# The third block's attention in two slots less: sums issued once their inputs are there, three reciprocals in one slot

## The chip, the cores and the metric

The kernel runs on one core of a Trainium2 chip. The metric is the device time of one execution in microseconds. The core has a matrix engine (PE), a vector engine (DVE), an engine for activations and copies (ACT), a general engine (POOL) and an engine that issues transfers (SP). Each runs its own queue of instructions in order, and they are tied together by semaphores.

## What is computed

64 images become 64 tokens each of 64 features, 4096 tokens in all. Four blocks follow, each an attention part and a mixture of experts, all in fp32. The change touches the attention of the third block (index 2 in the code):

```
def _L2_attn_ref(x, time_w, time_mix_k, time_mix_v, time_mix_r, Wk, Wv, Wr, Wo):
    ...
    xx = jnp.pad(x, ((0, 0), (1, 0), (0, 0)))[:, :-1]
    xk = x * time_mix_k + xx * (1.0 - time_mix_k)
    xv = x * time_mix_v + xx * (1.0 - time_mix_v)
    xr = x * time_mix_r + xx * (1.0 - time_mix_r)
    k = jnp.exp(jnp.clip(xk @ Wk, -60.0, 30.0))
    v = xv @ Wv
    r = xr @ Wr
    sum_k = jnp.cumsum(k, axis=1)
    kv = k * v
    ...
    W = jnp.where(d >= 0, time_w[jnp.clip(maxlen - 1 - d, 0, maxlen - 1)], 0.0)
    wkv = jnp.einsum('tu,buc->btc', W, kv)
    rwkv = jax.nn.sigmoid(r) * wkv / sum_k
    return rwkv @ Wo
...
h = h + _L1_attn_ref(_layernorm(h, axis=-1), ...)
h = h + _L1_ffn_ref(_layernorm(h, axis=-1), ...)
h = h + _L2_attn_ref(_layernorm(h, axis=-1), ...)
h = h + _L2_ffn_ref(_layernorm(h, axis=-1), ...)
```

The mixtures route each token to two of 8 experts (of 16 in the last block); the kernel computes every expert for every token and weights the outputs.

## The kernel before

The 4096 tokens are kept as four quarters, g = 0 to 3, of 1024 tokens. For each block n and quarter g there is an attention thread (`a1_*`, `a2_*`, `a3_*`, one generator for each engine), a run of expert steps, and a `finish` thread that adds the experts' sum to the residual and normalizes. The first block's attention is a front part of its own and is not touched.

The order of all this is made by a planner (`plan`), which counts in slots. An expert step takes one slot: in it PE runs `expert_up`, in the next `expert_down`. ACT activates between them, DVE scales one slot after the step (`expert_scale`), POOL adds two slots after it (`expert_add`). Block 0 has 8 steps for each quarter, block 1 has 4 (of two experts each), blocks 2 and 3 have 16. Each attention thread is a list of pieces with offsets. An offset is reached one slot after the one before it, unless the piece there claims PSUM banks that are not free. The ring has three banks (5, 6, 7); a claim is of one bank or of two neighbouring ones and is held until the offset in its fourth field. Of the free banks the one used longest ago is taken. The expert steps of block n and quarter g may begin when the thread has reached `MIXED_AT[n]`, and all expert steps run in one fixed sequence, block by block and quarter by quarter.

From the slots each engine's queue is written out. For every slot it issues the pieces of the finish threads, then those of the attention threads (block by block, and within a block quarter 0 before 1, 2 and 3), with the expert step ahead of them on PE and behind them on DVE, ACT and POOL. A slot has no duration: it only says what is issued before what. On all engines but PE a piece at offset o is issued one slot after offset o - 1 was reached.

The pieces of the third block's attention, with their offsets before. PE turns the tokens (0), computes keys and receptances (1, line 1396) and values (3, line 1406), the cumulated sum of the keys ("c", 5, line 1414), the decayed sum of keys times values ("w", 8, line 1417), the transposes of the result ("r", 9, line 1422), the product with Wo ("o", 10, line 1430, two banks), the tokens' transposes ("tokens", 15), the routing's logits (16, two banks) and the transposes of the routing weights (19). ACT copies the tokens twice, the second time shifted by one (1, lines 1446 and 1447), takes the exponentials (3, lines 1451 and 1453), copies the result (10). DVE clips the keys (2, line 1470), multiplies by the values (4, line 1474), forms the denominator and the first of four reciprocals (6, lines 1478 and 1484), the second (7), the third and fourth (8), the product of both (9, line 1489), adds to H (11, line 1494); then come a layer norm and two parts of the routing (17 and 18, small instructions of lines 1217 to 1219 and 369 to 389). POOL clears the first token of each shifted image (1, line 1511) and computes the deviation of a double norm in nine instructions (14, lines 350 to 358).

In slots, before: the expert steps of block 1 stand at 37 to 40, 45 to 48, 53 to 56 and 66 to 69; those of block 2 begin at 76, 92, 108 and 124; those of block 3 begin at 140 and run to 203. The attention of block 2 begins at slots 49, 57, 64 and 77. In the trace `expert_up` is line 1021, `expert_down` 1033, the experts' activation 1046, the scaling 1079, POOL's addition 1093, the last additions of a quarter by DVE (`experts_end`) 1103, the transposes of the experts' sum 1113. The tokens' transposes of all attention threads have line 1179, their logits 1193, the weights' transposes 1238; the last product of a layer norm on DVE has line 362.

## Time and profile before

| | us |
|---|---|
| median of three runs | 858.7 |
| the three runs | 851.99, 858.7, 861.14 |
| the profiled execution | 864.87 |
| its span, first to last instruction | 863.1 |

The profile is of one execution. Busy time counts what an engine executes; an engine's idle time is given with what ended it. The clock that the throttle grants to PE is given as a share of 2.4 GHz: 1.00 is 2.4 GHz, 0.50 is 1.2 GHz. Over the whole span it was 0.885. A slot of the plan is not in the trace; it is found again by the lines of its pieces.

### The profile page before, as it was taken

To read this page: it belongs to the slowest core of one execution; us is meant where nothing else is said; L and a number is where in the kernel's file an instruction comes from. 1 tells how busy PE (TensorE), PEld (TensorE's weight loads), DVE (VectorE), ACT (ScalarE), POOL (GpSimd) and SP (SyncE) were. 2 spreads that over 40 slices of the span, in tenths; PEclk is the share of its full clock that TensorE was granted. 3 is DMA by queue.
4 is the path that set the end of the run, shared out by engine and by line. 5 is a ranking of instruction groups with operands and counts; after the bars stand their busy time and mean duration, and the time that the engine had idled before them with its cause. 6 is when DMAs were issued, how large, how long until landed. Compare 5 with 4: busy or idle time off the path is not lost.

```text
span 863.1 us, 13401 instructions
## 1 busy us (share of the span) xinstructions
PE 708.8 (82%) x5068; PEld 283.8 (33%) x5068; DVE 481.9 (56%) x805; ACT 438.7 (51%) x627; POOL 353.0 (41%) x313
## 2 busy tenths in 40 slices
PE   3637976857999776866685998999999999999992
PEld 1204541334223233343533422333333333322220
DVE  0326889834377878668557565233433645475443
ACT  0105778942557533442252665756566565564561
POOL 1013568713466743413053333112123242655584
PEclk9968999885899957786586999999999999998996
DMA  9991134010000030421040311101111232333451
GB/s 235 250 198 34 34 82 137 1 58 18 0 1 1 1 75 26 100 72 28 2 98 10 92 51 51 49 25 50 42 36 50 54 96 70 82 98 100 122 138 34
DMA packets 29696, 58.30 MB, mean 68 GB/s; under 512 B 16896, under 2 KB 17984, under 8 KB 28480
## 3 DMA queue, kind: packets, MB, share of 16 engines
q1 hardware_dynamic: 28768, 56.75, 25.3%
q8 instruction: 41, 0.67, 0.3%
q10 hardware_dynamic: 864, 0.69, 0.3%
q14 instruction: 23, 0.19, 0.1%
HBM read 53.75 MB, written 2.62 MB: 65 GB/s over the span
## 4 chain that ended last, share of the span: by engine, by line
PE 40%; DVE 7%; POOL 3%; issue 2%; ACT 1%; POOLq 0%; DVEq 0%
PE PS L1021 13%; PE PS L1033 13%; PE PS L1556 2%; PE PS L1534 2%; PE PS L1545 2%; PE PS L1585 2%; DVE BIG L1079 1%; PE PS L1193 1%; PE PS L1396 1%; PE PS L1179 1%; POOL YE L1093 1%; PE PS L1406 1%; PE PS L1592 1%; PE PS L1113 1%; PE PS L1238 1%
## 5 line engine op out<-in xcount | busy, mean ns | idle before, releaser
L1046 ACT ACTIVATE BIG<-PS,p_b 128x512 f32<-128x512 f32 x352 | 222.9, 684 | 128.6 <-PE PS L1021 127.9
L1093 POOL TENSOR_TENSOR YE<-YE,BIG 128x512 f32<-128x512 f32 x124 | 164.7, 1328 | 210.0 <-DVE BIG L1079 185.0
L1021 PE MATMUL PS<-XM,p_w 64*128 64x512 f32 x704 | 215.3, 658 | 4.2 <-ACT BIG L1046 4.2
L1033 PE MATMUL PS<-BIG,p_w 128*64 128x512 f32 (+1 forms) x768 | 197.6, 648 | 9.2 <-DVE BIG L1079 8.5
L1079 DVE SCALAR_TENSOR_TENSOR BIG<-PS,p_b2T,BIG 128x512 f32<-128x512 f32 x116 | 86.0, 747 | 145.1 <-PE PS L1033 128.6
L1021 PEld LDWEIGHTS PS<-XM,p_w 64*128 64x128 f32 x704 | 60.9, 192 | 104.9 <-ACT BIG L1046 64.4
L1033 PEld LDWEIGHTS PS<-BIG,p_w 128*64 128x64 f32 (+1 forms) x768 | 36.0, 138 | 144.5 <-issue 85.5
L342 POOL TENSOR_SCALAR SMALL<-SMALL 128x8 f32<-128x8 f32 x20 | 3.9, 196 | 103.9 <-DVE SMALL L338 103.3
L771 POOL TENSOR_TENSOR BIG<-p_w,WORK 128x768 f32<-128x768 f32 (+2 forms) x22 | 36.9, 1693 | 20.1 <-ACT p_w L708 11.0
L342 POOL TENSOR_SCALAR LNS<-LNS 128x8 f32<-128x8 f32 x16 | 3.5, 217 | 97.4 <-DVE LNS L338 96.7
L797 ACT ACTIVATE XT<-XT 128x2048 f32<-128x2048 f32 (+1 forms) x22 | 38.2, 1750 | 8.7 <-DVE XT L771 6.7
L797 ACT ACTIVATE BIG<-BIG 128x2048 f32<-128x2048 f32 (+1 forms) x22 | 38.2, 1751 | 7.3 <-DVE BIG L771 4.2
L343 POOL TENSOR_TENSOR SMALL<-SMALL,HALFPOW 128x8 f32<-128x8 f32 x20 | 33.3, 1665 | 1.7
L811 PE MATMUL PS<-XT,p_w 128*32 128x128 f32 (+3 forms) x256 | 24.6, 489 | 9.9 <-ACT XT L797 9.8
L811 PE MATMUL PS<-BIG,p_w 128*32 128x128 f32 (+3 forms) x256 | 23.8, 475 | 10.8 <-ACT BIG L797 10.7
L1074 DVE SCALAR_TENSOR_TENSOR BIG<-PS,p_b2T,IMGS 128x512 f32<-128x512 f32 x28 | 20.9, 747 | 20.0 <-PE PS L1033 18.5
L771 POOL TENSOR_TENSOR XT<-p_w,WORK 128x768 f32<-128x768 f32 (+2 forms) x18 | 29.9, 1668 | 3.9 <-PE PS L811 3.9
L612 PE MATMUL PS<-BIG,p_rowmap 112*32 112x448 f32 x128 | 19.7, 748 | 13.7 <-DMA BIG<-in_x 13.7
L771 DVE TENSOR_TENSOR XT<-p_w,PS 128x1024 f32<-128x1024 f32 (+4 forms) x22 | 29.4, 1356 | 2.5 <-PE PS L811 2.4
L1113 PE MATMUL PS<-p_I,YE 128*128 128x128 f32 x64 | 13.2, 340 | 18.5 <-DVE YE L1103 18.5
L343 POOL TENSOR_TENSOR LNS<-LNS,HALFPOW 128x8 f32<-128x8 f32 x16 | 26.7, 1671 | 1.3
L771 DVE TENSOR_TENSOR BIG<-p_w,PS 128x1024 f32<-128x1024 f32 (+3 forms) x22 | 25.7, 1186 | 0.3 <-PE PS L811 0.2
(268 smaller groups left out, 1012.8 us busy)
## 6 DMA issues: line engine op xcount, KB each, us to landing
BIG<-w_scratch SPq DMA_DIRECT2D x128, 256.0 KB, 3.9
BIG<-in_x SPq DMA_DIRECT2D x8, 1568.0 KB, 17.8
p_w<-in_w SPq DMA_DIRECT2D x2, 1024.0 KB, 4.8
p_w<-in_w SPq DMA_DIRECT2D x3, 512.0 KB, 3.5
h_scratch<-XA SPq DMA_DIRECT2D x32, 32.0 KB, 5.6
LNB<-XA SPq DMA_DIRECT2D x32, 32.0 KB, 2.0
H<-h_scratch SPq DMA_DIRECT2D x8, 128.0 KB, 3.1
out<-H SPq DMA_DIRECT2D x8, 128.0 KB, 3.0
```

Source lines behind the costliest of these rows:

```text
L343: nc.gpsimd.tensor_tensor(stat(st, 3, g), stat(st, 3, g), HALFPOW[:, 0:8], ALU.pow).then_inc(S["rstd"], 1)
L612: ins = nc.tensor.matmul(PS[32 * g:32 * g + 32, b, 0:448], w["rowmap"][:, c, :], IMG[0:112, u % 3, 2 * g:2 * g + 2, c, :], start=c == 0, s ...
L771: return tensor_tensor(gate_view(x)[:, first:first + n], u, c, ALU.add)
L797: nc.scalar.activation(GATE[x % 4][:, 0:n], GATE[x % 4][:, 0:n], ACT.Sigmoid).then_inc(s_gate, 1)
L811: ins = nc.tensor.matmul(PS[32 * g:32 * g + 32, q % 2, 0:8 * ni].rearrange("p (t i) -> p t i", t=8), w["w0"][:, k, :], gate[:, p - first + ...
L1021: nc.tensor.matmul(PS[:, ZBANKS[h % 3], :], w[f"w1_{n}"][r, c * P:(c + 1) * P], XM[r, g * 512:(g + 1) * 512], start=True, stop=True).then_ ...
L1033: ins = nc.tensor.matmul(PS[64 * b:64 * b + 64, YBANKS[o % 2], :], w[f"w2_{n}"][r, c, :], HB[r, k % 2, b * 512:(b + 1) * 512], start=start ...
L1046: nc.scalar.activation(HB[:, k % 2, b * 512:(b + 1) * 512], PS[:, ZBANKS[h % 3], :], GELU[n], bias=w[f"b1_{n}"][:, c:c + 1]).then_inc(s_ha ...
L1074: ins = nc.vector.scalar_tensor_tensor(out=by_image(term), in0=by_image(y), scalar=b2, in1=IMGS[:, e, g, :].unsqueeze(2).broadcast_to([P, ...
L1079: ins = nc.vector.scalar_tensor_tensor(out=term, in0=y, scalar=b2, in1=WB[:, u, 512 * (o % 2):512 * (o % 2) + 512], op0=ALU.add, op1=ALU.mult)
L1093: nc.gpsimd.tensor_tensor(YE[:, m % 2, :], YE[:, m % 2, :], TERM[:, o % 2, :], ALU.add).then_inc(s_termed, 1)
L1113: ins = nc.tensor.transpose(PS[:, b, i * P:(i + 1) * P], YE[:, m % 2, i * P:(i + 1) * P], w["I"][:, :])
```

## The change

It moves pieces of the third block's attention to earlier offsets, on all engines, and puts three of the four reciprocals at one offset. The instructions themselves are the same. "c" goes from offset 5 to 4, "w" from 8 to 6, "r" from 9 to 7, "o" from 10 to 8, and all behind it by two. The denominator and the first reciprocal go from 6 to 5, the other three reciprocals to 6, the product from 9 to 7. `MIXED_AT` of the block goes from 19 to 17 and its length from 21 to 19.

```
...
         FINISH = (13, 7, 7, 8)
-        MIXED_AT = (0, 14, 19, 26)
+        MIXED_AT = (0, 14, 17, 26)
         SPACING = (0, 4, 4, 8)
...
                       (10, "tokens", 1, 11), (11, "logits", 2, 12), (14, "weights", 1, 15)],
-                  2: [(0, "x", 1, 1), (1, "k", 2, 3), (3, "v", 2, 4), (5, "c", 1, 6), (8, "w", 1, 9), (9, "r", 1, 10), (10, "o", 2, 11),
-                      (15, "tokens", 1, 16), (16, "logits", 2, 17), (19, "weights", 1, 20)],
+                  2: [(0, "x", 1, 1), (1, "k", 2, 3), (3, "v", 2, 4), (4, "c", 1, 5), (6, "w", 1, 7), (7, "r", 1, 8), (8, "o", 2, 9),
+                      (13, "tokens", 1, 14), (14, "logits", 2, 15), (17, "weights", 1, 18)],
                   3: [(0, "x", 1, 1)]
...
                   + [(22, "tokens", 1, 23), (23, "logits", 2, 24), (26, "weights", 1, 27)]}
-        LENGTH = {"finish": 14, 1: 16, 2: 21, 3: 28}
+        LENGTH = {"finish": 14, 1: 16, 2: 19, 3: 28}
         RING = (5, 6, 7)
...
                             ins.then_inc(ring.filled[x + b], 1)
-            yield 5
+            yield 4
             pe.wait_ge(s_kexp, g + 1)
...
             nc.tensor.matmul(PS[:, x, :], w["cum"][:, :], KK, start=True, stop=True).then_inc(ring.filled[x], 1)
-            yield 8
+            yield 6
             x = ring.claim(pe, ("w", 2, g))
             nc.tensor.matmul(PS[:, x, :], w["toep"][:, :], KV, start=True, stop=True).then_inc(ring.filled[x], 1)
-            yield 9
+            yield 7
             ring.wait_drained(pe, ("w", 2, g))
...
             ins.then_inc(ring.filled[x], 1)
-            yield 10
+            yield 8
             ring.wait_drained(pe, ("r", 2, g))
...
                         ins.then_inc(ring.filled[x + b], 1)
-            yield 15
+            yield 13
             pe.wait_ge(lnm[2]["out"], g + 1)
             transpose_tokens(pe, ("tokens", 2, g), XC, g)
-            yield 16
+            yield 14
             ring.wait_drained(pe, ("tokens", 2, g))
             route_logits(pe, 2, g, XM[:, block(g, 512)])
-            yield 19
+            yield 17
             route_weights(pe, 2, g)
...
             nc.scalar.activation(by_row(RR), kr[:, :, :, 64:128], ACT.Exp, scale=-1.0).then_inc(ring.drain(("k", 2, g)), 1)
-            yield 10
+            yield 8
             copy_bank(s, ("r", 2, g), XS)
-            yield 13
+            yield 11
             ln_square(s, lnm[2], g, g, square_scratch(2, g))
+            yield 14
+            copy_bank(s, ("tokens", 2, g), XM[:, block(g, 512)])
             yield 16
-            copy_bank(s, ("tokens", 2, g), XM[:, block(g, 512)])
+            route_tanh(s, 2, g)
             yield 18
-            route_tanh(s, 2, g)
-            yield 20
             route_copy(s, 2, g)
...
             nc.vector.tensor_tensor(by_row(KV), by_row(KK), pair(x), ALU.mult).then_inc(ring.drain(("v", 2, g)), 1)
-            yield 6
+            yield 5
             x = ring.wait_filled(v, ("c", 2, g))
...
             for i in range(4):
-                if i in (1, 2):
-                    yield 6 + i
+                if i == 1:
+                    yield 6
                 ins = nc.vector.reciprocal(DN[:, block(i, P)], DN[:, block(i, P)])
             ins.then_inc(s_recip2, 1)
-            yield 9
+            yield 7
             v.wait_ge(s_recip2, g + 1)
...
             nc.vector.tensor_tensor(RR, DN, PS[:, x, :], ALU.mult).then_inc(ring.drain(("w", 2, g)), 1)
-            yield 11
+            yield 9
             x = ring.wait_filled(v, ("o", 2, g))
...
             ring.wait_drained(v, ("o", 2, g))
-            yield 12
+            yield 10
             ln_head(v, lnm[2], g, g, hg, LNS)
+            yield 11
+            ln_var(v, lnm[2], g, g, square_scratch(2, g), LNS)
             yield 13
-            ln_var(v, lnm[2], g, g, square_scratch(2, g), LNS)
+            ln_scale(v, lnm[2], g, g, tiles(XC, g), LNS)
             yield 15
-            ln_scale(v, lnm[2], g, g, tiles(XC, g), LNS)
-            yield 17
             route_first(v, 2, g, stat(LNS, 0, g))
-            yield 18
+            yield 16
             route_second(v, 2, g)
...
             nc.gpsimd.memset(XS[:, :, 0:1], 0.0).then_inc(s_zero, 1)
-            yield 14
+            yield 12
             twice_normed(p, lnm[2], g, LNS)
```

## Rows read from the trace of the kernel before

**Rows 1.** The page's first part: busy time, share of the span, instructions of each engine.
```profile
PE 708.8 (82%) x5068; PEld 283.8 (33%) x5068; DVE 481.9 (56%) x805; ACT 438.7 (51%) x627; POOL 353.0 (41%) x313
```

**Rows 2.** Busy time by stretch: length, the five engines in order, PE clock, DMA.
```profile
383.00:471.40 88.40, 59.50 (x391) 33.87 (x388) 60.92 (x112) 27.27 (x44) 30.55 (x38) 0.69 0.19 46
452.00:472.00 20.00, 9.08 (x54) 6.22 (x55) 16.27 (x38) 3.21 (x6) 6.76 (x11) 0.57 0.00 0
472.00:500.00 28.00, 27.78 (x184) 11.93 (x182) 16.18 (x48) 17.90 (x30) 7.46 (x12) 1.00 0.32 78
500.00:863.00 363.00, 339.95 (x1850) 111.17 (x1848) 171.18 (x283) 207.32 (x336) 144.03 (x123) 0.97 0.25 68
```

**Rows 3.** PE's waits: first row 383 to 471.4 us, others 471.4 on.
```profile
PE PS L1179 <- DVE LNB L362: 7.0, 1, 7.0
...
PE PS L1113 <- DVE YE L1103: 4.5, 3, 2.6
...
PE PS L1406 <- ACT BIG L1453: 0.2, 1, 0.2
```

**Rows 4.** Timeline of PE: start us, us, line, operation, count, idle before and releaser.
```profile
396.35 1.98 PE L1033 MATMUL PS<-BIG,p_w 64*64 64x512 f32 x8 [4.61 <-DVE BIG L1079]
...
427.55 1.01 PE L1238 MATMUL PS<-p_I,BIG 128*16 128x128 f32 x4 [1.25 <-ACT BIG L1447]
...
432.07 2.39 PE L1021 MATMUL PS<-XM,p_w 64*128 64x512 f32 x6
...
471.46 3.06 PE L1021 MATMUL PS<-XM,p_w 64*128 64x512 f32 x8
...
477.03 1.13 PE L1021 MATMUL PS<-XM,p_w 64*128 64x512 f32 x4
```

**Rows 5.** Timeline of DVE, 394 to 468 us.
```profile
394.89 1.31 DVE L1079 SCALAR_TENSOR_TENSOR BIG<-PS,p_b2T,BIG 128x512 f32<-128x512 f32 x2
...
399.72 1.41 DVE L1103 TENSOR_TENSOR YE<-YE,BIG 128x512 f32<-128x512 f32 x2
401.04 1.76 DVE L1484 RECIPROCAL BIG<-BIG 128x128 f32<-128x128 f32 x2
...
439.03 0.75 DVE L1079 SCALAR_TENSOR_TENSOR YE<-PS,p_b2T,BIG 128x512 f32<-128x512 f32 x1 [1.55 <-PE PS L1033]
...
451.82 1.41 DVE L1103 TENSOR_TENSOR YE<-YE,BIG 128x512 f32<-128x512 f32 x2
...
460.17 0.22 DVE L1217 TENSOR_TENSOR BIG<-PS,LNS 128x64 f32<-128x64 f32 x1
...
463.63 1.76 DVE L1484 RECIPROCAL BIG<-BIG 128x128 f32<-128x128 f32 x2
...
467.54 0.68 DVE L1489 TENSOR_TENSOR BIG<-BIG,PS 128x512 f32<-128x512 f32 x1
```

**Rows 6.** The reciprocals' line: duration in ns, min, median and max.
```profile
L1484 DVE RECIPROCAL BIG<-BIG x12: 893/944/953, 394.0 to 502.7; 128x128 f32<-128x128 f32 x12
```

**Rows 7.** Timeline of POOL, and of DVE behind its last instruction.
```profile
478.26 0.11 POOL L1511 MEMSET BIG<- 128x8 f32 x1 [10.26 <-ACT BIG L1447]
480.85 0.25 POOL L350 TENSOR_SCALAR LNS<-LNS 128x8 f32<-128x8 f32 x1 [2.48 <-DVE LNS L338]
...
486.11 0.69 DVE L362 TENSOR_TENSOR LNB<-LNB,LNS 128x512 f32<-128x512 f32 x1 [2.99 <-POOL LNS L357]
```

**Rows 8.** Timeline of ACT: a table load and the exponential behind it.
```profile
483.39 1.28 ACT L1451 ACT_TABLE_LOAD   x1
484.68 0.63 ACT L1451 ACTIVATE BIG<-BIG 128x512 f32<-128x512 f32 x1
```

**Rows 9.** Busy time by stretch around a wait of PE, then PE behind it.
```profile
518.00:520.00 2.00, 0.34 (x2) 0.00 (x0) 0.45 (x1) 0.69 (x2) 1.92 (x4) 1.00 0.00 0
522.00:523.00 1.00, 1.00 (x6) 0.28 (x4) 0.10 (x1) 0.86 (x2) 0.00 (x0) 0.50 0.71 184
...
521.99 1.97 PE L1033 MATMUL PS<-BIG,p_w 128*64 128x512 f32 x4
```

More of the change, by code:

```diff
@@ L114, in build @@
         FINISH = (13, 7, 7, 8)
-        MIXED_AT = (0, 14, 19, 26)
+        MIXED_AT = (0, 14, 17, 26)
         SPACING = (0, 4, 4, 8)
@@ L123, in build @@
                       (10, "tokens", 1, 11), (11, "logits", 2, 12), (14, "weights", 1, 15)],
-                  2: [(0, "x", 1, 1), (1, "k", 2, 3), (3, "v", 2, 4), (5, "c", 1, 6), (8, "w", 1, 9), (9, "r", 1, 10), (10, "o", 2, 11),
-                      (15, "tokens", 1, 16), (16, "logits", 2, 17), (19, "weights", 1, 20)],
+                  2: [(0, "x", 1, 1), (1, "k", 2, 3), (3, "v", 2, 4), (4, "c", 1, 5), (6, "w", 1, 7), (7, "r", 1, 8), (8, "o", 2, 9),
+                      (13, "tokens", 1, 14), (14, "logits", 2, 15), (17, "weights", 1, 18)],
                   3: [(0, "x", 1, 1)]
@@ L1409, in a2_pe @@
                             ins.then_inc(ring.filled[x + b], 1)
-            yield 5
+            yield 4
             pe.wait_ge(s_kexp, g + 1)
@@ L1423, in a2_pe @@
             ins.then_inc(ring.filled[x], 1)
-            yield 10
+            yield 8
             ring.wait_drained(pe, ("r", 2, g))
@@ L1432, in a2_pe @@
                         ins.then_inc(ring.filled[x + b], 1)
-            yield 15
+            yield 13
             pe.wait_ge(lnm[2]["out"], g + 1)
             transpose_tokens(pe, ("tokens", 2, g), XC, g)
-            yield 16
+            yield 14
             ring.wait_drained(pe, ("tokens", 2, g))
             route_logits(pe, 2, g, XM[:, block(g, 512)])
-            yield 19
+            yield 17
             route_weights(pe, 2, g)
@@ L1453, in a2_act @@
             nc.scalar.activation(by_row(RR), kr[:, :, :, 64:128], ACT.Exp, scale=-1.0).then_inc(ring.drain(("k", 2, g)), 1)
-            yield 10
+            yield 8
             copy_bank(s, ("r", 2, g), XS)
-            yield 13
+            yield 11
             ln_square(s, lnm[2], g, g, square_scratch(2, g))
+            yield 14
+            copy_bank(s, ("tokens", 2, g), XM[:, block(g, 512)])
             yield 16
-            copy_bank(s, ("tokens", 2, g), XM[:, block(g, 512)])
+            route_tanh(s, 2, g)
             yield 18
-            route_tanh(s, 2, g)
-            yield 20
             route_copy(s, 2, g)
@@ L1481, in a2_dve @@
             for i in range(4):
-                if i in (1, 2):
-                    yield 6 + i
+                if i == 1:
+                    yield 6
                 ins = nc.vector.reciprocal(DN[:, block(i, P)], DN[:, block(i, P)])
             ins.then_inc(s_recip2, 1)
-            yield 9
+            yield 7
             v.wait_ge(s_recip2, g + 1)
@@ L1489, in a2_dve @@
             nc.vector.tensor_tensor(RR, DN, PS[:, x, :], ALU.mult).then_inc(ring.drain(("w", 2, g)), 1)
-            yield 11
+            yield 9
             x = ring.wait_filled(v, ("o", 2, g))
@@ L1495, in a2_dve @@
             ring.wait_drained(v, ("o", 2, g))
-            yield 12
+            yield 10
             ln_head(v, lnm[2], g, g, hg, LNS)
+            yield 11
+            ln_var(v, lnm[2], g, g, square_scratch(2, g), LNS)
             yield 13
-            ln_var(v, lnm[2], g, g, square_scratch(2, g), LNS)
+            ln_scale(v, lnm[2], g, g, tiles(XC, g), LNS)
             yield 15
-            ln_scale(v, lnm[2], g, g, tiles(XC, g), LNS)
-            yield 17
             route_first(v, 2, g, stat(LNS, 0, g))
-            yield 18
+            yield 16
             route_second(v, 2, g)
@@ L1511, in a2_pool @@
             nc.gpsimd.memset(XS[:, :, 0:1], 0.0).then_inc(s_zero, 1)
-            yield 14
+            yield 12
             twice_normed(p, lnm[2], g, LNS)
```

8 lines of the change are left out of this document (4 added, 4 removed).

## The prediction

> **What bounds the kernel now.** Names used here: 2.g is the third block's attention for quarter g (a2 of the code), 1.g the second block's, and X.g the experts of block X. UP and DN are the two matmul pieces of one expert step, SC its scaling on VectorE, END the last addition of a group of experts, fin the layer norm behind them.
>
> I read the share of each engine first, then the same by stretch. TensorE (PE) is busy 82% of the span [rows 1]. By stretch that average splits. From 472 us to the end PE is busy 368 of 391 us at a granted clock of 0.97 to 1.00, so whatever starts the third block's experts earlier ends the kernel earlier, and whatever adds PE time there is paid in full. From 452 to 472 us PE is busy 9.1 of 20 us, at a clock near 1.2 GHz, while VectorE (DVE) is busy 16.3 [rows 2]. Then I read the waits of PE. Before 471.4 us the longest is 7.0 us, one wait for DVE's norm of 2.1; after it the waits for other engines sum to 9.4 us in eight rows, from 4.5 down to 0.2 [rows 3]. So the wait to attack is the one before UP of the first expert step of block 2 (471.46), and it ends on DVE.
>
> PE is in order. In the planner's order the first UP of 2.0 stands behind the last piece of 2.2's attention (transposes L1422, matmuls L1430), which needs the product RR of 2.2 on DVE. DVE's own timeline from the END of 1.3 (451.82) to the end of that RR (467.54 + 0.68) is without a gap: 16.4 us [rows 5]. That is the chain.
>
> **What the change does to the order.** I worked the planner's rules through with the new offsets. Up to slot 53 nothing changes. In 2.0 the cumulated sum goes from slot 55 to 54, the decayed sum from 58 to 56, the transposes from 59 to 57. Then the matmuls with Wo need two neighbouring banks and get them at slot 63 instead of 64: one of the two slots saved is lost to banks. "logits" of 2.0 no longer has to wait for a bank pair (72 becomes 69). The first expert step of block 2 goes from slot 76 to 73, all later ones with it, and from the first expert step of 2.1 on the order on all engines is the old one, three slots earlier. A slot has no length; only what moved past what counts. No instruction is added or removed.
>
> **Part 1, before END 1.3.** DVE now does den and the first reciprocal of 2.0 ahead of SC of step (1,2,1), and the other three reciprocals ahead of SC (1,2,2). Two of them used to run after END 1.2 (401.04), in the shadow of the transposes that END 1.2 releases [rows 5]. A reciprocal takes 0.88 to 0.94 us [rows 6]. PE also places the cumulated sum (1.1 us) one step earlier. SC (1,2,1) now begins 1.6 us later (den 0.7, one reciprocal 0.9), at 390.7, and ends at 392.0; DN (1,2,2) waits for it and ends at 393. On DVE a norm and a centring (3 us as before) and three reciprocals (2.7) follow SC (1,2,1). So SC (1,2,2) begins near 397.6 instead of 394.89, DN (1,2,3) near 399 instead of 396.35 [rows 4], END 1.2 near 402.4 instead of 399.72: 2.7 us late, and the norm of 1.3 behind it 2.3 us late. Against that, PE has the decayed sum and transposes of 2.0 (3 us) already behind it, so the tokens of 1.3 and the keys of 2.1 come about 1.4 us early. The routing weights of 1.3 then lose 1.6 us (427.55 becomes 429.1), since their bank now is the one of 2.1's decayed sum and must wait for 2.1's RR. What follows them is the UP of (1,3,0) and no longer the keys of 2.2 (2 us at 2.4 GHz, 3.8 us at 1.2 GHz), so that UP stays at 432.1 [rows 4]. The weights reach SBUF 1.6 us later; the first SC of 1.3 at 439.03 waited for PE and for no DMA [rows 5], and I take it that it does not wait now. With gelu, exponential and gelu again on ScalarE and POOL's nine-instruction norm of 2.0 as before, END 1.3 comes at 451.1: **-0.7 us**. Its bounds are -3 and +2.7 (the whole lateness of END 1.2 carried over).
>
> **Part 2, from END 1.3 to RR of 2.2.** Out of the 16.4 us go den (0.7) and one reciprocal (0.9) of 2.2, which now stand before END 1.3 in a stretch where DVE had gaps; the reductions of 2.1's and fin 1.3's variance and the norm of 2.1 (0.6 each from start to start) now stand behind RR. In comes the addition of 2.1's attention to H (0.7). 16.4 - 3.4 + 0.7 = 13.7: **-2.7 us**. The routing's first part (460.17 to 463.63, 3.5 us) stays in the chain [rows 5].
>
> **Part 3, from RR to the first UP.** It took 3.2 us, with the clock already rising during it. Transposes 1.1, copy 0.6, matmuls 2.0 at 1.2 GHz make 3.8: **+0.6 us**. So the UP comes near 468.7 instead of 471.46. PE has been at work for less time by then. The first eight UP instructions took 3.06 us before, where two groups of four at 2.4 GHz (1.13 each) take 2.26 [rows 4]; I expect about 1.5 us lost to the low clock instead of 0.8: **+0.7 us**. The tokens' transposes of 2.1 (0.66) move behind the first UP, into the stretch without slack: **+0.7 us**.
>
> **Part 4, a wait that the change makes.** POOL is in order too. Before, it cleared the shifted tokens of 2.3 (478.26, 0.1 us) a slot ahead of the double norm of 2.2, which ran from 480.85 to about 486.1, 5.3 us [rows 7]. Both now fall in slot 77, and within a slot quarter 2 comes before quarter 3: the clearing waits for the whole norm, and the keys' matmuls of 2.3 on PE wait for the clearing, with all expert steps behind them. The norm of 2.2 starts when its variance is there, near 477.7 (END of Wo matmuls 468.7, addition, norm of 2.1 at 472.8 because POOL does fin 1.3 and 2.1 first, centring, square, sum behind the fourth UP). It ends near 483.1; PE gets to the keys near 481.7. **+1.5 us**; bounds 0 (PE is that late itself) and 5.3 (the whole norm). Behind it, the exponentials of 2.3 now stand after the copy of 2.2's tokens on ScalarE and one slot before the values' matmuls, which waited 0.22 us before [rows 3]. Copy, table load 1.28, exponentials 1.2 [rows 8] end near 491.3, PE is there at 490.3: **+1.0 us**, bounds 0 and 2.5.
>
> On that table load: the load began at 483.39 and the exponential at 484.68, 1.29 us later, with nothing between [rows 8]. The Trainium skill (ScalarE: Activation LUTs, What ACT_TABLE_LOAD costs) adds a drain of about 1.38 us and calls the whole switch 2.66 us; by that the last term would be an estimated +2.4 and the sum +2.5 us. The trace shows no such drain, and I stay with the row.
>
> **The sum.** -0.7 - 2.7 + 0.6 + 0.7 + 0.7 + 1.5 + 1.0 = **+1.1 us**. The profiled execution took 864.87 us with a span of 863.1, 0.7% above the median of 858.7; its span would become 864.2. Carried over to the median: **859.8 us**. 1% (8.6 us) is about what a measurement of this kernel tells from no change, since its three runs lie 9 us apart.
>
> **Rivals.**
> - *The gain survives.* PE is late enough at 2.3's keys, or 2.2's norm early enough, that the two new waits cost nothing: -0.7 - 2.7 + 0.6 + 0.7 + 0.7 = -1.4, 857.3 us. For it: an UP delayed anywhere delays PE against POOL. Against: POOL must do three norms in a row (fin 1.3, 2.1, 2.2).
> - *Delay in the second block.* The 2.7 us by which END 1.2 comes late reach END 1.3: +1.1 + 0.7 + 2.7 = +4.5, 863.2 us. For it: DN and SC of 1.2 wait for each other. Against: PE idles 29 of the 88.4 us from 383 to 471.4 [rows 2], so most is absorbed.
> - *The clock comes up* (faster). PE's 9.1 busy us from 452 to 472 ran near 1.2 GHz [rows 2]. If the 7.0 us wait goes and the clock holds 2.4 GHz there, up to 4.5 us go with it: -0.7 - 2.7 - 4.5 = -7.9, 850.8 us, and with one more microsecond it passes 1%. Against: gaps of several us stay around the routing of 2.0, and 13.7 us of DVE remain.
> - *The clearing stalls the experts* (slower). The norm of 2.2 starts just as PE arrives: a 5.3 us wait, 1.0 us at the values, and the clock falls twice. Such a fall is in the trace: PE was busy 0.34 of 2 us from 518 to 520, the clock stood at 0.50 in 522 to 523, and the DN there took 1.97 us instead of 1.08; with the transposes behind it, 1.5 us lost [rows 9]. -1.4 + 5.3 + 1.0 + 3.0 = +7.9, 866.6 us. It becomes slower by over 1% with a third fall.
>
> The Trainium skill (TensorE: Matmul & The Clock Gate, HAM oscillation) describes such falls of the clock behind waits of PE; the trace agrees with one at 522 us, and its size is taken from there.
>
> **How the numbers follow.** The forecast case has a chance of 0.45, the surviving gain 0.23, the delay in the second block 0.12, the clock gain 0.10, the stall 0.10. The first three lie within 1%: 0.80. The clock case counts as faster (0.10), the stall as slower (0.10). The range goes from 851 us (the clock case) to 867 us (the stall): it leaves out what lies beyond these two, and a median of few runs of a kernel whose runs lie between 851.99 and 861.14 can lie in either half of it. All terms but the two waits come from durations in rows; these waits are differences of two arrival times 480 us into the run and the weakest part.
>
> **What would show it.** Right: END 1.3 within 1 us of 451.8, the first UP of block 2 at 468 to 469.5, a wait of PE L1396 for POOL's clearing (L1511) near 482, the PE clock near 0.5 in 455 to 470, and from there on the same rows. DVE's solid stretch before RR of 2.2 is then 13.7 us. Part 4 is wrong if L1396 waits for nothing; part 1 if END 1.3 moves by over 2 us; part 2 if the stretch is not shorter. The forecast as a whole falls if the stretch from the first UP of block 2 to the end changes by more than 5 us.

## The result

The changed kernel took 864.8 us (median of 21 runs, 856.9 to 873.0), the kernel before 858.5 in its 21: ratio 1.007, 95% interval 1.0045 to 1.0095. Slower by 0.7%, about 6 us, and within the 1% that the prediction called no change.

The page's first part of the changed kernel, then its busy time by the same stretches as [rows 2]:

```profile
span 864.4 us, 13402 instructions
PE 707.8 (82%) x5068; PEld 281.5 (33%) x5068; DVE 482.6 (56%) x805; ACT 439.2 (51%) x627; POOL 353.7 (41%) x313
```

```profile
383.00:471.40 88.40, 60.80 (x412) 33.00 (x412) 61.90 (x114) 30.35 (x48) 29.99 (x38) 0.77 0.24 57
452.00:472.00 20.00, 15.64 (x74) 6.92 (x74) 12.88 (x24) 8.48 (x14) 7.76 (x14) 0.68 0.33 81
472.00:500.00 28.00, 24.80 (x158) 10.67 (x156) 15.48 (x43) 14.93 (x24) 8.13 (x11) 0.94 0.14 39
500.00:863.00 363.00, 337.50 (x1836) 110.03 (x1836) 169.84 (x284) 205.17 (x333) 142.91 (x122) 0.97 0.24 67
```

The work of each engine is the same as in [rows 1]. From 452 to 472 us PE is now busy 15.6 us instead of 9.1, because the first UP of block 2 comes at 460.39 instead of 471.46; ahead of it PE still waits for DVE. From 472 to 500, where PE was busy 27.8 of 28 us, it is busy 24.8 at a clock of 0.94 instead of 1.00. The gain is there, and it was given back behind it.

**Three stretches.** Two events cut every trace at the same work. Up to the transposes of the experts' sum of 1.1 (the first L1113 after 360 us) every kernel here issues the instructions of the kernel before, in the same order. Stretch A goes from there to the first UP of block 2, B from that UP to the transposes of the experts' sum of 2.0 (the L1113 after 500 us), "rest" from there to the end. All in us; the kernels of the experiments are explained below.

| kernel | begins at | A | B | rest | A + B + rest |
|---|---|---|---|---|---|
| before | 371.7 | 99.8 | 52.4 | 339.2 | 491.4 |
| before_again | 365.6 | 99.0 | 51.5 | 337.7 | 488.2 |
| changed | 369.1 | 91.3 | 66.2 | 337.8 | 495.3 |
| a_again | 368.0 | 90.4 | 66.4 | 337.6 | 494.4 |
| after_5 | 363.8 | 90.1 | 66.4 | 337.6 | 494.1 |
| a_zero | 372.4 | 93.7 | 62.8 | 337.5 | 494.1 |
| a_q3old | 371.4 | 93.8 | 57.7 | 340.4 | 491.9 |
| a_q3old_zero | 368.6 | 90.5 | 55.9 | 339.8 | 486.2 |
| a_q3old_zero_5 | 370.0 | 92.1 | 54.2 | 341.2 | 487.4 |
| b_q3new | 369.7 | 98.8 | 60.9 | 335.7 | 495.4 |
| b_recips | 367.1 | 99.4 | 53.0 | 339.2 | 491.6 |
| a_mixed18 | 377.3 | 94.7 | 64.7 | 336.2 | 495.7 |
| a_q01_zero | 369.7 | 88.1 | 61.8 | 338.9 | 488.8 |
| a_swap | 364.2 | 90.3 | 62.8 | 336.3 | 489.4 |

The two traces of the kernel before have a mean of 489.8, the three of the changed kernel 494.6: +4.8 us, which fits the +6 of the timed runs. A is 8.8 us shorter (99.4 to 90.6), B 14.3 us longer (52.0 to 66.3), the rest 0.8 us shorter. Where quarter 3's schedule is longer or shorter, a piece or two of it (0.6 to 1.9 us each) falls on the other side of the end of B; there only the sum of all three should be compared.

PE's waits in B of the changed kernel (in us, times, longest):

```profile
PE PS L1422 <- DVE BIG L1489: 3.3, 1, 3.3
PE PS L1179 <- DVE LNB L362: 2.0, 1, 2.0
PE PS L1396 <- issue: 2.0, 1, 2.0
PE PS L1406 <- ACT BIG L1453: 1.0, 1, 1.0
```

The second was there before. The others are new or, for L1406, five times as long as in [rows 3]. PE's timeline around them:

```profile
459.34 1.11 PE L1422 MATMUL PS<-p_I,BIG 128*128 128x128 f32 x4 [2.27 <-DVE BIG L1489]
460.39 2.08 PE L1021 MATMUL PS<-XM,p_w 64*128 64x512 f32 x4
462.25 1.81 PE L1430 MATMUL PS<-p_wo,BIG 64*128 64x64 f32 x16
463.86 1.51 PE L1021 MATMUL PS<-XM,p_w 64*128 64x512 f32 x4
...
476.88 2.47 PE L1396 MATMUL PS<-p_wkrv,BIG 64*128 64x128 f32 x32 [1.98 <-issue]
479.08 1.98 PE L1021 MATMUL PS<-XM,p_w 64*128 64x512 f32 x4
480.99 1.45 PE L1033 MATMUL PS<-BIG,p_w 128*64 128x512 f32 x4
...
486.13 2.00 PE L1406 MATMUL PS<-p_wkrv,BIG 64*128 64x64 f32 x32 [1.03 <-ACT BIG L1453]
...
503.13 1.12 PE L1422 MATMUL PS<-p_I,BIG 128*128 128x128 f32 x4 [3.32 <-DVE BIG L1489]
504.18 2.08 PE L1021 MATMUL PS<-XM,p_w 64*128 64x512 f32 x4
506.18 1.97 PE L1033 MATMUL PS<-BIG,p_w 128*64 128x512 f32 x4
508.09 1.02 PE L1238 MATMUL PS<-p_I,BIG 128*16 128x128 f32 x4
```

The first UP of block 2 (460.39) stands ahead of the product with Wo of 2.2 (L1430), no longer behind it. Behind the waits of 2.0 and 3.3 us PE's instructions run at 1.2 GHz for a while (granted clock 0.50 from 479 to 481 and from 504 to 508 us): an UP takes 1.98 and 2.08 instead of 1.13 us, a DN 1.45 and 1.97 instead of 1.08. The wait before L1396 is put down to "issue" by the view, but POOL shows what it was:

```profile
471.28 0.26 POOL L350 TENSOR_SCALAR LNS<-LNS 128x8 f32<-128x8 f32 x1 [3.36 <-DVE LNS L338]
...
476.53 0.20 POOL L358 TENSOR_TENSOR LNS<-LNS 128x8 f32<-128x8 f32 x1
476.67 0.11 POOL L1511 MEMSET BIG<- 128x8 f32 x1
```

The double norm of 2.2 takes 5.4 us, the clearing of 2.3's first tokens comes right behind it, and PE's keys start 0.1 us after that.

Added up from start to start against the timeline of before, B has more of: the product with Wo, which moved in (0.9 at 2.4 GHz), the tokens' transposes of 2.1 (0.6), the low clock at its start (1.1), the wait for the clearing (2.0) and the slow clock behind it (1.6), the wait for the exponentials (1.0 - 0.2 = 0.8), the wait for RR of 2.3 (3.3) and the slow clock behind it (2.7), the slow clock behind the wait of 2.0 us that was there before (0.7). That is 13.7 of the 13.8 us by which B differs in these two traces.

The waits repeat in the other two traces of the changed kernel, the slow clock doesn't. There it costs 2.7 us at the start of B instead of 1.1, and 1.5 behind the wait for RR of 2.3 instead of 2.7, and B is 66.4 us all the same. Nor is every such wait followed by it. The wait for the tokens of 2.3 near the end of B is 2.0 us in the changed kernel (first two rows) and in a_zero (last two, an experiment below), and only in the first PE falls to 1.2 GHz behind it; in the two traces of the kernel before it falls in one and not in the other:

```profile
522.33 0.77 PE L1179 MATMUL PS<-p_I,LNB 128*128 128x128 f32 x4 [1.99 <-DVE LNB L362]
523.03 2.08 PE L1021 MATMUL PS<-XM,p_w 64*128 64x512 f32 x4
```

```profile
526.33 0.66 PE L1197 MATMUL PS<-p_I,LNB 128*128 128x128 f32 x4 [1.98 <-DVE LNB L380]
526.92 1.13 PE L1039 MATMUL PS<-XM,p_w 64*128 64x512 f32 x4
```

### The profile page after: what moved, and what is told of

The parts are those of the page before. It is cut to its first block, busy times and chain, and to the rows that moved or that the text cites. A ratio compares the mean times of both kernels' runs of the same rounds, so it can differ in the third digit from the quotient of the medians.

```text
span 864.4 us, 13402 instructions
## 1 busy us (share of the span) xinstructions
PE 707.8 (82%) x5068; PEld 281.5 (33%) x5068; DVE 482.6 (56%) x805; ACT 439.2 (51%) x627; POOL 353.7 (41%) x313
## 4 chain that ended last, share of the span: by engine, by line
PE 34%; DVE 7%; POOL 6%; issue 2%; ACT 1%; POOLq 0%; DVEq 0%
PE PS L1021 11%; PE PS L1033 11%; POOL YE L1093 2%; PE PS L1556 2%; PE PS L1534 2%; PE PS L1545 2%; PE PS L1585 2%; DVE BIG L1079 1%; PE PS L1179 1%; PE PS L1592 1%; PE PS L1193 1%; POOL SMALL L343 1%; PE PS L1238 1%; DVE BIG L1484 1%; PE PS L1113 1%
## 5 line engine op out<-in xcount | busy, mean ns | idle before, releaser
L1021 PE MATMUL PS<-XM,p_w 64*128 64x512 f32 x704 | 216.7, 668 | 2.9 <-ACT BIG L1046 2.9
L1021 PEld LDWEIGHTS PS<-XM,p_w 64*128 64x128 f32 x704 | 60.8, 194 | 101.4 <-ACT BIG L1046 61.3
L342 POOL TENSOR_SCALAR LNS<-LNS 128x8 f32<-128x8 f32 x16 | 3.5, 218 | 94.4 <-DVE LNS L338 93.7
L1113 PE MATMUL PS<-p_I,YE 128*128 128x128 f32 x64 | 11.4, 305 | 18.1 <-DVE YE L1103 18.1
## 6 DMA issues: line engine op xcount, KB each, us to landing
BIG<-in_x SPq DMA_DIRECT2D x8, 1568.0 KB, 16.4
```

What stands on the lines that cost most here:

```text
L1021: nc.tensor.matmul(PS[:, ZBANKS[h % 3], :], w[f"w1_{n}"][r, c * P:(c + 1) * P], XM[r, g * 512:(g + 1) * 512], start=True, stop=True).then_ ...
L1113: ins = nc.tensor.transpose(PS[:, b, i * P:(i + 1) * P], YE[:, m % 2, i * P:(i + 1) * P], w["I"][:, :])
```

## The experiments

The theory: the shorter A is real, and the waits that the new order makes in B, with the clock behind them, give it back (theory 1). The rivals: the clock alone, since the stream starts earlier and colder (theory 2); or waits that only move to the next link when one is removed (theory 3). In kernels with added lines the line numbers are 18 higher (L1440 is L1422, L1507 is L1489, L1197 is L1179, L1424 is L1406, L1414 is L1396, L1039 is L1021, L380 is L362). Ratios are to the kernel before, timed beside each one on the same chip.

**a_again and after_5**: the changed kernel, twice more.

> The changed kernel itself, once more, as the base for the other three. Two stretches are read in every trace: A, from the transposes of the experts' sum of 1.1 (first L1113 before 375 us; up to there all queues are the same) to the first UP of block 2, and B, from that UP to the transposes of the experts' sum of 2.0 (L1113). Before: A 99.8 us, B 52.4. Changed kernel: A 91.3, B 66.2. Expected again within 1.5 us each, and 1.007 times the kernel before. If the two stretches move by more from one execution to the next, no theory that rests on them can be told apart by single profiles.

> The changed kernel in the same call and on the same chip, so that the two can be set side by side: 1.005 to 1.007 by its own 21 runs; A 90 to 92, B 66 to 67 and the wait of 3.32 us before L1422 for the third time. If the loss is chance, 1.000 and another B.

Measured: 1.0034 (0.9987 to 1.0081) for a_again and 1.0102 (1.0046 to 1.0159) for after_5; A 90.4 and 90.1, B 66.4 both times, and the wait before L1422 3.32 us in all three traces. The two ratios lie on both sides of 1.007. The loss is not chance.

**before_again**: the kernel before, one more trace.

> The kernel before, a second trace of it, to see how far its stretches repeat: A 99.8, B 52.4, and from the first L1113 before 375 us to the end 491.4 us. Three traces of the changed kernel gave 495.3, 494.4 and 494.1 for the latter. If the time of the first 370 us alone makes the spread of the runs, the second trace gives 491 to 492 again; if the later stretches scatter as much, it can lie anywhere from 487 to 496, and the differences of single traces below 4 us mean nothing.

Measured: A 99.0, B 51.5, sum 488.2 where the first had 491.4. The stretches behind the first cut thus scatter by 3 us in the kernel before (1 in the changed one), more than I had expected, but far less than the point where they begin: 363.8 to 377.3 us over all traces here, with the same order of instructions up to there. I therefore read differences of 5 us in the sum from single traces, and none of 2 us; two and three traces are few for such a rule. A wait by itself repeats to 0.2 us.

**a_zero**: the clearing ahead of the double norm.

```
+        def clear_pool(p, g):
+            XS = tile3(piece(2, g, 1))
+            yield 1
+            ring.wait_drained(p, ("x", 2, g))
+            nc.gpsimd.memset(XS[:, :, 0:1], 0.0).then_inc(s_zero, 1)
...
-            running = threads(p, (a1_pool, a2_pool, a3_pool), finish_pool)
+            running = [Thread((2, 2, g), clear_pool(p, g)) for g in range(MG)] + threads(p, (a1_pool, a2_pool, a3_pool), finish_pool)
```

> The changed kernel with one edit: on POOL the clearing of the shifted tokens of quarter g is issued ahead of everything else of its slot, so that the double norm of 2.2 (5.4 us) no longer stands before the clearing of 2.3. Theory 1 (three waits in the stream of expert steps cost what was gained): the 2.0 us wait before L1396 near 476 us goes, and with it the fall of the clock behind it (1.7 us): B 62 to 63 us, the other waits stay, time 3 us below the changed kernel. Theory 2 (the clock, not the waits: PE starts the stream earlier and colder): B stays within 1.5 us of 66.2. Theory 3 (the wait only moves on to the next link, the exponentials or RR of 2.3): the L1396 wait goes, that before L1406 or L1422 grows by as much, B 65 to 66.

Measured: 0.9984 (0.9941 to 1.0026). The wait before L1396 is gone and B is 62.8 us, 3.4 less. The wait does come back in part at the next link, the tokens of 2.2, which need the same double norm:

```profile
487.64 0.66 PE L1197 MATMUL PS<-p_I,LNB 128*128 128x128 f32 x4 [1.59 <-DVE LNB L380]
491.40 2.00 PE L1424 MATMUL PS<-p_wkrv,BIG 64*128 64x64 f32 x32 [1.03 <-ACT BIG L1471]
508.40 1.11 PE L1440 MATMUL PS<-p_I,BIG 128*128 128x128 f32 x4 [3.32 <-DVE BIG L1507]
```

So theory 1 holds for this wait and theory 3 for a part: 1.8 to 2.0 us of waiting became 1.6, and the new wait has no slow clock behind it. That is worth about 1.9 us of the 3.4 (the slow clock had cost 1.6); the other 1.6 us are the clock that stayed high behind the wait at the end of B, as shown above, which the edit does not explain. The time and the stretches disagree here: by the ratios it is 0.5% below a_again on the same chip, with intervals that overlap; its sum of stretches (494.1) is hardly below the changed kernel's, since its A was 3 us longer, all of it before the end of 1.3. The keys and values of 2.1 show why, in this kernel and in a_q3old_zero, which have the same order there:

```profile
405.67 3.73 PE L1414 MATMUL PS<-p_wkrv,XT 64*128 64x128 f32 x32
...
413.09 3.68 PE L1424 MATMUL PS<-p_wkrv,XT 64*128 64x64 f32 x32 [3.10 <-ACT XT L1471]
```

```profile
401.34 2.06 PE L1414 MATMUL PS<-p_wkrv,XT 64*128 64x128 f32 x32
...
407.39 2.15 PE L1424 MATMUL PS<-p_wkrv,XT 64*128 64x64 f32 x32 [3.10 <-ACT XT L1471]
```

PE ran them at 1.2 GHz in the one (granted clock 0.50) and at 2.4 in the other, 3.2 us apart, with the same instructions and nearly the same waits before them. In the traces whose order up to the first UP is the same but for the place of the clearing on POOL, A goes with it: 90.1 to 90.5 us where both ran at 2.4 GHz (a_again, after_5, a_q3old_zero, a_swap), 91.3 and 92.1 where the values ran at 1.2 (the first trace of the changed kernel, a_q3old_zero_5), 93.7 and 93.8 where both did (a_zero, a_q3old).

**a_q3old**: quarter 3 on its old offsets, the others on the new ones.

```
+        NEWQ = (0, 1, 2)
+        NEWER = {0: 0, 1: 1, 2: 2, 3: 3, 4: 4, 5: 4, 6: 5, 7: 6, 8: 6}
+
+        def at2(g, o):
+            return NEWER.get(o, o - 2) if g in NEWQ else o
...
-            yield 8
+            yield at2(g, 8)
             x = ring.claim(pe, ("w", 2, g))
```

> The changed kernel, but quarter 3 of the third block's attention keeps its old offsets (quarters 0 to 2 have the new ones); the start of block 2's experts stays where the change put it. Theory 1: the 3.3 us wait of PE's transposes L1422 for RR of 2.3 near 500 us, and the 2.7 us that the low clock costs behind it, belong to quarter 3's shorter schedule. They go: A 91, B 60 us, time equal to the kernel before (0.998 to 1.002). The wait before L1396 stays. Theory 2 (clock alone): B 65 to 67, time as the changed kernel, 1.007.

Measured: 0.9952 (0.9909 to 0.9996), the best ratio but one. The wait before L1422 is gone, B 57.7 us, and 60 had been expected. The wait of 2.0 us for the tokens' norm of 2.3 (L362), which the kernel before has too, left B as well (1.5 us of it are left), with these transposes, which now stand behind the end of B. The wait before L1396 stays, 1.8 us. The sum is 491.9 us, 2.7 below the changed kernel's mean, with A at its longer value (93.8).

**a_q3old_zero**, and the same kernel timed more often as **a_q3old_zero_5**: both edits.

> Both edits: quarter 3 on its old offsets and the clearing ahead of the double norm. Theory 1: both waits and both falls of the clock go, B 56 to 57 us with A at 91, together 4 to 5 us less than the 152.2 of the kernel before: 0.995. Theory 2: 1.007. Theory 3 (waits move on): B 60 or more, at or above 1.000.

> The version with quarter 3 on its old offsets and the clearing ahead of the double norm, timed in more rounds. Its trace had 146.4 us for A and B together, 5.8 below the kernel before; 2.5 of these us of work were only moved behind the end of B if the rest of the run is compared too (339.8 instead of 337.6 us in the changed kernel, 339.2 before). If the three stretches tell the whole: 0.993 to 0.995 times the kernel before, interval below 1. If the gain of one trace is chance: 0.998 to 1.002.

Measured: 0.9975 (0.9929 to 1.0022) and 1.0012 (0.9970 to 1.0055); sums 486.2 and 487.4 us, 7 to 8 below the mean of the changed kernel and 2 to 4 below that of the kernel before. What is left of the waits:

```profile
480.60 0.66 PE L1197 MATMUL PS<-p_I,LNB 128*128 128x128 f32 x4 [1.55 <-DVE LNB L380]
```

and the 1.03 us at the values. a_q3old_zero_5 and after_5 ran side by side on one chip: 857.0 us for this one, 862.3 for the changed one. It gives the loss back. That it is faster than the kernel before is not shown: the stretches say 0.996, the two ratios together 1.000. The 0.993 to 0.995 expected of a_q3old_zero_5 did not come; 1.0012 lies in the range that was named for a gain by chance.

**b_q3new**: the kernel before with the new offsets for quarter 3 alone.

> The kernel before, with the new offsets for quarter 3 of the third block's attention alone; the first expert step of block 2 stays in slot 76. If the shorter schedule of quarter 3 by itself makes the collision on VectorE (its three reciprocals and RR behind both parts of the routing of 2.2), then PE's transposes L1422 wait 3.3 us near 500 us here too, the low clock adds up to 2.7, A stays 99.8 and B goes from 52.4 to 55.5 to 58.5: 1.004 to 1.007 times the kernel before. If the collision needs the earlier start of block 2's experts as well, there is no such wait, B stays within 1 us of 52.4 and the time is the same (1.000).

Measured: 1.0054 (1.0010 to 1.0098), which the interval of the whole change (1.0045 to 1.0095) contains. A 98.8, B 60.9, sum 495.4, and the same wait to the hundredth:

```profile
499.90 1.12 PE L1440 MATMUL PS<-p_I,BIG 128*128 128x128 f32 x4 [3.32 <-DVE BIG L1507]
```

The slow clock behind it cost 2.5 us. B is 2.4 us above the range expected: the logits of 2.3 (1.0) moved into it, and PE waits 1.1 us more before the transposes at its end. So the collision needs nothing of the earlier start of block 2. The last quarter's shorter schedule loses time by itself, and by the plan it can gain none: its expert steps come 48 slots after the first. It is not the only loss: the clearing of 2.3 waits for the norm of 2.2, and that wait is not in this kernel. No kernel here has the new offsets for quarter 2 alone.

**b_recips**: reciprocals two to four of the kernel before at one offset.

```
-                if i in (1, 2):
-                    yield 6 + i
+                if i == 1:
+                    yield 7
```

> The kernel before with one edit: reciprocals two to four all at offset 7 (two were at 8). All slots of the plan stay. If the reciprocals ahead of the experts' scaling delay the second block (the prediction's part 1), the end of 1.2 comes 0.9 to 1.8 us later and A is 100.5 to 101.5 instead of 99.8. If POOL, PE's cumulated sum or the early denominator made that delay in the changed kernel (28.0 to 30.2 us from the first L1113 to the next), A stays at 99.8. Time 1.000 to 1.002 either way.

Measured: 0.9992 (0.9938 to 1.0046); A 99.4, B 53.0, as before. From the first cut to the end of 1.2 (L1113 to L1113) 30.0 us, against 29.5 and 29.7 in the kernel before and 31.6 to 32.0 in the changed one. Putting the reciprocals into one slot costs 0.4 us of the 2.2 there (0.9 to 1.8 was expected if they made the delay) and nothing in the whole. The rest of the 2.2 comes with what else moved there (the cumulated sum, the denominator, the first reciprocal and the last three by one slot more); which of them was not separated.

**a_mixed18**: the first UP of block 2 behind the product with Wo again.

```
+        def mixed_at(n, g):
+            return 18 if n == 2 else MIXED_AT[n]
...
-                    if c > 0 or n == 0 or reached(n, n, g, MIXED_AT[n]):
+                    if c > 0 or n == 0 or reached(n, n, g, mixed_at(n, g)):
```

(`MIXED_AT` itself, from which the weights' transfers are timed, stays.)

> The changed kernel, with the experts' start of block 2 one offset later (18), so that its first UP stands behind the last matmuls of 2.2 (L1430) instead of ahead of them. In the changed kernel UP came 1.1 us after RR of 2.2, before it 3.2 us. If only the order of the two changes: A 93 to 94 instead of 91, B 1 to 2 us shorter (64 to 65), A and B together within 1 us of 157. If the early UP itself costs (PE cold at the start of the stream), together they are 1.5 us or more below 157. Time 1.005.

Measured: 1.0075 (1.0030 to 1.0121); A 94.7, B 64.7. The time is that of the changed kernel. A grew by 4.1 us over the mean of that kernel's traces, B shrank by 1.6; but 1.6 us of A's growth lie before the transposes of 1.3's sum, which the edit does not reach. From L1422 to the first UP it takes 3.55 us instead of 1.05, +2.5; behind it, up to and with the third step, 7.9 us instead of 8.7, 10.3 and 10.3 in the three traces of the changed kernel, -1.9 in the mean. The wait before L1422 of 2.3 was 4.40 us instead of 3.32, with less slow clock behind it (1.6 us); why it grew is open. A and B together are 159.4, more than the 157 and 1 expected. The sum of all, 495.7, is 1.1 above the mean. Whether an UP stands before or behind these matmuls is worth nothing measurable, and nothing points to an early UP costing something by itself, for which A and B would have had to come out below 157. Theory 2 is not the cause of the loss; that the low clock at the start of B is a part of it (1.1 to 2.7 us more than before) remains.

**a_q01_zero**: new offsets for quarters 0 and 1 alone, with the clearing first, and with each store of routing weights behind the one before it (shown).

```
+                        if x:
+                            sp.wait_ge(s_wstored, 16 * x)
                         sp.dma_start(wscratch[n][g], WT[0:2 * NE[n], x % 2, :]).then_inc(s_wstored, 16)
```

> New offsets for quarters 0 and 1 only, 2 and 3 keep the old ones; the clearing is issued ahead of the double norm; each store of routing weights is issued after the one before it has landed. Then the first UP of block 2 (slot 73) no longer stands behind RR of 2.2 at all, only behind the routing of 2.0. If RR of 2.2 is the chain that bounds A, A falls by 2 to 4 us below the 91 of the changed kernel, to 87 to 89; B then has to take in the rest of 2.2 (transposes, matmuls with Wo) and is 57 to 60. Together 146 (as with quarters 0 to 2 new) if PE's work is the limit, 0.993; over 149 if the moved pieces make new waits.

Measured: 0.9972 (0.9933 to 1.0011); A 88.1, B 61.8, sum 488.8. A fell as expected, by 2.5 us, and the wait for RR of 2.2 came up behind the first UP instead:

```profile
462.91 1.11 PE L1440 MATMUL PS<-p_I,BIG 128*128 128x128 f32 x4 [3.02 <-DVE BIG L1507]
```

DVE's solid stretch from END 1.3 to RR of 2.2 is 15.9 us here (446.98 to 462.86), and PE waits for parts of it ahead of the UP and behind it. The sum is 5.8 us below the changed kernel's and 2 above that of a_q3old_zero. This is theory 3 in its plain form, for A. A and B together are 149.9 and the ratio is 0.9972, where 146 and 0.993 were expected if PE's work were the limit: the moved pieces make a new wait. The values of 2.3 wait 1.79 us for the exponentials instead of 1.03, and from 488 to 495 us PE runs at 1.2 GHz (granted clock 0.52).

**a_swap**: the changed kernel, with quarter 3 ahead of quarter 2 within a slot on DVE.

```
             running = threads(v, (a1_dve, a2_dve, a3_dve), finish_dve)
+            x = len(BLOCKS) + BLOCKS.index((2, 2)) - MG
+            running[x], running[x + 1] = running[x + 1], running[x]
```

> The changed kernel; only VectorE's order within a slot is another: pieces of quarter 3 of the third block's attention ahead of those of quarter 2. The three reciprocals of 2.3 then stand before the routing's first part of 2.2 (4 us), and RR of 2.3 before its second part (1.0 us). If both routing parts and the reciprocals in series make the 3.32 us wait of L1422, the wait shrinks by the second part alone, to 2.0 to 2.3 us, because the first part still has to be passed. If the wait is for something else (the decayed sum, a bank), it stays 3.3 us.

Measured: 0.9944 (0.9898 to 0.9989), the best ratio of all, with all offsets of the changed kernel. B 62.8 instead of 66.3 us, the sum 489.4: 5 below the changed kernel's, and that of the kernel before (489.8), so the stretches don't bear out that it is faster than that one. The wait shrank by 2.1 us, more than the 1.0 to 1.3 expected. DVE in the changed kernel and in this one:

```profile
493.77 0.75 DVE L1079 SCALAR_TENSOR_TENSOR BIG<-PS,p_b2T,BIG 128x512 f32<-128x512 f32 x1 [0.40 <-PE PS L1033]
494.84 0.22 DVE L1217 TENSOR_TENSOR BIG<-PS,LNS 128x64 f32<-128x64 f32 x1 [0.32 <-PE PS L1193]
495.10 0.85 DVE L1219 TENSOR_TENSOR BIG<-BIG,p_rb 128x64 f32<-128x64 f32 x1
...
498.89 2.58 DVE L1484 RECIPROCAL BIG<-BIG 128x128 f32<-128x128 f32 x3
...
502.39 0.68 DVE L1489 TENSOR_TENSOR BIG<-BIG,PS 128x512 f32<-128x512 f32 x1
```

```profile
489.32 0.75 DVE L1079 SCALAR_TENSOR_TENSOR BIG<-PS,p_b2T,BIG 128x512 f32<-128x512 f32 x1 [0.41 <-PE PS L1033]
489.99 2.57 DVE L1484 RECIPROCAL BIG<-BIG 128x128 f32<-128x128 f32 x3
492.48 0.16 DVE L1217 TENSOR_TENSOR BIG<-PS,LNS 128x64 f32<-128x64 f32 x1
492.67 0.22 DVE L1219 TENSOR_TENSOR BIG<-BIG,p_rb 128x64 f32<-128x64 f32 x1
...
495.84 0.69 DVE L1489 TENSOR_TENSOR BIG<-BIG,PS 128x512 f32<-128x512 f32 x1
```

And PE behind it:

```profile
496.58 0.66 PE L1422 MATMUL PS<-p_I,BIG 128*128 128x128 f32 x4 [1.22 <-DVE BIG L1489]
```

From the scaling to the start of RR it is 8.6 us in the one and 6.5 in the other. The second part of the routing (1.0) is out of the way; the reciprocals run in the time in which DVE had waited for the logits (0.3); and L1219 takes 0.22 instead of 0.85 us (0.6). These three make 1.9 of the 2.1 us. So the wait is made of the routing's two parts and the three reciprocals in series, as argued.

## Why the prediction was right, and where it was not

**By its own signs** the forecast got the time right and most of the way there wrong. It said 859.8 us, 1.1 more than before; the changed kernel took 864.8, 6.3 more, still inside the range and the 1%. Two signs came: DVE's solid stretch before RR of 2.2 is 13.75 us, and L1396 waits for the clearing. The others did not. END 1.3 comes 3.7 us sooner behind the first cut, where over 2 was to make part 1 wrong and -3 was its bound. The first UP of block 2 comes at 460.39, not at 468 to 469.5 (the trace begins A 2.6 us sooner, which explains only that much). From 455 to 470 us the clock is 0.62 to 0.77 in the three traces, not near 0.5. And from the first UP to the end it is 404.0 us instead of 391.6: +12.4, where more than 5 was to bring the forecast down as a whole. It falls by that test. That the time still lay within 1% is luck: a gain in A and a loss in B, both far larger than forecast, cancelled.

**The bound** was read rightly: behind the first UP of block 2 PE is the limit (busy 337.5 of 363 us from 500 us on), and what the waits and the clock added there shows in the time.

**Part 2** (-2.7 us from END 1.3 to RR of 2.2) was exact, in size and in what it is made of. END 1.3 now begins at 445.54 and RR ends at 459.29: 13.75 us where 13.7 was forecast and 16.4 stood before [rows 5].

```profile
445.54 1.41 DVE L1103 TENSOR_TENSOR YE<-YE,BIG 128x512 f32<-128x512 f32 x2
...
450.28 2.58 DVE L1484 RECIPROCAL BIG<-BIG 128x128 f32<-128x128 f32 x3
...
458.61 0.68 DVE L1489 TENSOR_TENSOR BIG<-BIG,PS 128x512 f32<-128x512 f32 x1
```

**Part 1** (-0.7 us up to END 1.3) had the right signs and the wrong size. The end of 1.2 came 2.2 us late in its stretch (2.7 forecast). Behind it END 1.3 came 5.8 us sooner after END 1.2, where 3.4 was forecast: together -3.7. The forecast let PE's keys of 2.1 run at the low clock, as they did in the kernel before (first row); they took 2.06 in the changed kernel (second row), and in two of its three traces the values behind them ran at 2.4 GHz too; and the routing weights of 1.3 came 0.6 us early in place of 1.6 late:

```profile
406.50 3.33 PE L1396 MATMUL PS<-p_wkrv,XT 64*128 64x128 f32 x32
```

```profile
401.34 2.06 PE L1396 MATMUL PS<-p_wkrv,XT 64*128 64x128 f32 x32
...
424.37 1.01 PE L1238 MATMUL PS<-p_I,BIG 128*16 128x128 f32 x4 [2.37 <-DVE XT L1489]
```

Where that clock stayed low, in a_zero, A was 93.7 us, 5.7 below the kernel before: the forecast's -2.8 and the -2.7 of the misplaced product below. So the term that was off in part 1 is a clock that goes either way: worth 3 us in A, high for the keys in all three traces of the changed kernel and low for most of their 3.1 to 3.8 us in the two of the kernel before, in b_q3new and in b_recips. The last row bears out the bank: these transposes now wait for 2.1's RR (L1489), where they had waited for a copy [rows 4].

**Part 3** put the first UP behind the product with Wo. The new plan has both in slot 73, and within a slot the expert step goes first on PE, which the description of the kernel says. RR to UP took 1.1 us (-2.1) and not 3.8 (+0.6), and the product moved into B. a_mixed18 bears out that this misreading changed two terms and hardly the sum. So A came out at -8.8 instead of -2.8.

**Part 4** found two of the three waits by their mechanism and nearly by their size: 1.8 to 2.0 us for the clearing (1.5 forecast), and 1.03 for the exponentials where 0.22 had stood (+0.8, forecast +1.0). Left out were the slow clock behind the first (1.6 us), which had been priced in the slower rival alone, and the third wait. **This is the step that failed**: "from the first expert step of 2.1 on the order on all engines is the old one" was true, but the pieces of 2.2 and 2.3 inside the sixteen steps before it were not looked at on DVE. There the routing of 2.2, now two slots later relative to the steps (its logits in the eighth slot after the first UP instead of the sixth), meets the reciprocals of 2.3, now in one slot and with RR in the slot right behind. 3.3 us of wait and 1.5 to 2.7 us of slow clock, 4.8 to 6.0 us; with this term alone the forecast would have been +5.9 to +7.1. The +1.1 is two errors that partly cancelled: A's gain too small by 6.0 (2.8 against 8.8), B's loss too small by 10.4 (3.9 against 14.3: in the mean of the traces the collision 5.3, the start of B with the moved product and the low clock 2.3, the clearing with the slow clock behind it 2.0, the slow clock behind the last wait 0.7).

**The rivals.** "The clock comes up" saw A's gain almost to the microsecond (-7.9 against -8.8), by another way: PE's work between 452 and 472 did not run at 2.4 GHz but at 0.68 of it, and the gain came from order and from DVE. "The clearing stalls the experts" had the right kind of loss (wait and fall of the clock, twice) with one of the two places wrong, and its 866.6 us are nearer to the 864.8 measured than the forecast's 859.8. Neither alone; both together.

**What the Trainium skill said.** The table load before the exponentials of 2.3 again took 1.28 us, and the exponential began 1.30 us after the load did:

```profile
483.66 1.28 ACT L1451 ACT_TABLE_LOAD   x1
484.96 0.63 ACT L1451 ACTIVATE BIG<-BIG 128x512 f32<-128x512 f32 x1
```

The further 1.38 us of the Trainium skill (ScalarE: Activation LUTs, What ACT_TABLE_LOAD costs) would have made the wait before L1406 2.4 us by estimate; it was 1.03 to 1.04 in the three traces. The row decides. The slow clock behind the waits for the clearing and for RR of 2.3 makes 4.3 of the 13.8 us of B in the first trace and 3.2 in the other two. The Trainium skill describes falls of the clock behind waits for DMA (TensorE: Matmul & The Clock Gate, HAM oscillation). The trace agrees that the clock falls, here behind waits of 1.8 to 3.3 us for other engines, though not behind each of them.

**Open.** What else than the reciprocals delays the end of 1.2 by 1.8 us; what makes the clock near 400 us, and behind a wait of 2.0 us, stay high in one trace and fall in another; why b_q3new's rest is 2.7 us shorter than the mean of the kernel before, of which the moved pieces explain about 1. A version with the swap and the clearing first was not run. Nor is any version here shown to be faster than the kernel before by both measures, the ratio and the stretches.

## What to carry to other kernels

When pieces of several threads are packed closer, follow each thread that runs beside the bound engine on every engine that it shares, and ask what now falls into the slots where its partner does its longest run; the thread that gates the next phase gains from a shorter schedule, the last one only gives up its slack. Price a wait of TensorE with the slow clock that can follow it, as a range: here the wait of 1.8 to 2.0 us for the clearing cost 3.4 to 3.6, that of 3.3 us cost 4.8 to 6.0, and one of 2.0 us cost nothing beyond itself in two traces. And cut the trace at events that all kernels share: behind such a cut the sum repeated to 1 to 3 us, while the whole span scattered by more than 10.

## What the runs showed of the hardware

The first stretch of this kernel, whose instructions are the same in all fourteen traces, ended between 363.8 and 377.3 us; this spread of 13.5 us is 1.6% of the span and can hide a change of 0.5% in a few runs.

VectorE's 128x64 addition L1219 took 0.85 us in the changed kernel and 0.22 in a_swap. In the former POOL's addition was running:

```profile
494.60 1.26 POOL L1093 TENSOR_TENSOR YE<-YE,BIG 128x512 f32<-128x512 f32 x1 [7.36 <-DVE BIG L1079]
```

It ends at 495.86, and L1219 (from 495.10) at 495.95, so it ended with POOL's. The Trainium skill (SBUF — State Buffer, SBUF: two separate sides) describes this: a VectorE operation with two SBUF inputs and a GpSimd operation that reads SBUF share a port pair, and the one that comes second is blocked for the whole of the other. The trace agrees for this pair, in the kernel before too (0.85 us, ending 0.1 us behind POOL's addition). It does not for every instruction of POOL: in the changed kernel the same L1219 took 0.23 us (472.64 to 472.87) inside POOL's 128x8 instruction L352 (471.94 to 473.61).
